# Four graph layers on one core: the second layer's small product taken with the aggregated chunk as the stationary operand, and two passes of the factor over pairs of turns

**Profiler page.** One profiled execution on the slowest core, in us unless ns is written; L12 is line 12 of the kernel. 1 busy time (PEld: TensorE's weight loads), 2 busy tenths in 40 slices (PEclk: granted clock), 3 DMA queues, 4 the chain that ended last, 5 costly groups with the idle time before them and its releaser, 6 DMA issues.

```text
span 1505.8 us, 23727 instructions
## 1 busy us (share of the span) xinstructions
PE 1256.7 (83%) x9199; PEld 914.5 (61%) x9199; DVE 1189.0 (79%) x1935; ACT 972.9 (65%) x1493; POOL 134.9 (9%) x93
## 2 busy tenths in 40 slices
PE   6999999999996899758887877499999995007997
PEld 5777777777775544342222222299999995006886
DVE  5787777777776123587888888899999998898994
ACT  6888888888885122266999999865665653631003
POOL 1000000000000000003444444200000000000000
PEclk9999999999998799967889899799999998558999
DMA  6555555555542000023343345777777761100001
GB/s 173 156 159 162 167 161 169 162 159 169 155 150 69 1 1 1 1 72 118 122 136 128 131 140 178 219 240 242 252 232 240 244 226 64 60 0 1 1 1 57
DMA packets 150706, 192.62 MB, mean 128 GB/s; under 512 B 9724, under 2 KB 121252, under 8 KB 150180
## 3 DMA queue, kind: packets, MB, share of 16 engines
q1 hardware_dynamic: 150404, 190.58, 39.2%
q0 software_dynamic: 192, 0.54, 0.1%
HBM read 147.02 MB, written 44.07 MB: 127 GB/s over the span
## 4 chain that ended last, share of the span: by engine, by line
PE 57%; DVE 16%; issue 11%; ACT 7%; POOL 7%; DMA 1%; SPq 1%; DVEq 0%; POOLq 0%; ACTq 0%
PE PS L676 14%; PE PS L866 11%; PE PS L649 9%; POOL arena L568 7%; PE PS L881 7%; PE PS L702 6%; PE PS L844 3%; DVE arena L1837 2%; DVE arena L1829 2%; PE PS L633 2%; PE PS L714 1%; DVE arena L1470 1%; DVE arena L1289 1%; DVE scal L1289 1%; DVE arena L1308 1%
## 5 line engine op out<-in xcount | busy, mean ns | idle before, releaser
L676 PE MATMUL PS<-A,arena 128*128 128x129 f32 x2048 | 260.2, 280 | 6.1 <-DVE arena L1470 6.0
L866 PE MATMUL PS<-T,arena 128*128 128x129 f32 x2048 | 245.4, 278 | 11.3 <-DVE arena L1837 11.2
L866 PEld LDWEIGHTS PS<-T,arena 128*128 128x128 f32 x2048 | 237.0, 193 | 14.3 <-issue 12.1
L676 PEld LDWEIGHTS PS<-A,arena 128*128 128x128 f32 x2048 | 238.8, 192 | 8.5 <-DVE arena L1470 6.0
L1191 ACT ACTIVATE arena<-arena,scal 128x512 f32<-128x512 f32 x256 | 170.7, 715 | 113.0 <-DVE arena L1829 112.8
L1470 DVE TENSOR_TENSOR arena<-arena,adjT 128x1024 f32<-128x1024 f32 x128 | 156.7, 1225 | 82.9 <-ACT arena L1018 82.5
L819 PE MATMUL PS<-T 128*128 128x512 f32 (+1 forms) x288 | 176.1, 697 | 53.6 <-DVE arena L1777 53.5
L649 PE MATMUL PS<-T 128*128 128x512 f16 x768 | 187.6, 381 | 0.0
L1460 DVE SCALAR_TENSOR_TENSOR arena<-arena,PS 128x1024 f32<-128x1024 f32 x128 | 156.3, 1221 | 19.5 <-PE PS L649 6.5
L1011 ACT ACTIVATE arena<-arena,scal 128x512 f32<-128x512 f32 x256 | 169.2, 710 | 0.0
L1837 DVE TENSOR_TENSOR arena<-arena,adjT 128x1024 f32<-128x1024 f32 x128 | 161.8, 1266 | 0.0
(11 more groups left out here) (191 smaller groups left out, 1600.0 us busy)
## 6 DMA issues: line engine op xcount, KB each, us to landing
arena<-in_adj_dram SPq DMA_DIRECT2D x128, 512.0 KB, 3.7
A<-factor SPq DMA_DIRECT2D x128, 512.0 KB, 4.5
factor<-arena SPq DMA_DIRECT2D x136, 256.0 KB, 2.5
arena<-row_scalar SPq DMA_DIRECT2D x14, 256.0 KB, 4.3
A<-in_x_dram SPq DMA_DIRECT2D x4, 512.0 KB, 6.1
x_spill<-A SPq DMA_DIRECT2D x1, 2048.0 KB, 7.5
h_spill<-arena SPq DMA_DIRECT2D x4, 512.0 KB, 4.2
T<-h_spill SPq DMA_DIRECT2D x4, 512.0 KB, 4.5
```

What stands on the lines that cost most here:

```text
L676: last = nc.tensor.matmul(out_group(c, k), ring[n % NR][:, at:at + P], X1[:, J, :], start=(J == 0 and k in (0, KT - 1)), stop=(J == NT - 1 ...
L866: last = nc.tensor.matmul(out2(c)[:, k // 2, k % 2, :], wbuf[n % NW][:, at:at + P], Trow1[:, J, :], start=(J == 0 and k % 2 == 0), stop=(J ...
```

**Timings so far.**

| what | before |
|---|---|
| time, median of 3 | 1505.45 us (1504.44 to 1507.68) |
| profiled execution: its own time, its span | 1507.8 us, 1505.8 us |
| mean granted TensorE clock | 0.914 |
| busy share of the span: TensorE, VectorE, ScalarE, GpSimd | 83%, 79%, 65%, 9% |
| 520 to 560 us (convolutions): TensorE, VectorE, ScalarE busy of 40 us; granted clock | 39.38, 9.00, 9.88; 1.00 |
| 760 to 800 us (factor): TensorE, VectorE, ScalarE, GpSimd busy of 40 us; granted clock | 33.42, 34.40, 38.99, 19.11; 0.86 |

**Computes.**

```python
def _L1_gnn_ref(x, adj, W1, b1, W2, b2, W3, b3):
    def _gcn(h, adj, W, b):
        return adj @ (h @ W) + b
    h = jax.nn.relu(_gcn(x, adj, W1, b1))       # F1 = 20
    h = jax.nn.relu(_gcn(h, adj, W2, b2))       # F2 = 20
    h = jax.nn.relu(_gcn(h, adj, W3, b3))       # D_OUT = 128
    return jax.nn.relu(h + x)
...
def logmap(p1, p2):                             # for all pairs of points
    sub = mobius_add(-p1, p2)
    sn = _norm(sub)
    return 2.0 / (sc * lambda_x(p1)) * artanh(sc * sn) * sub / sn
...
# --- layer 1 (adj_resnorm) ---
x = _layernorm(x + _L1_gnn_ref(x, adj, L1_gnn_W1, L1_gnn_b1, L1_gnn_W2, L1_gnn_b2, L1_gnn_W3, L1_gnn_b3), axis=-1)
# --- layer 2 (adj_resnorm) ---
x = _layernorm(x + _L2_gnn_ref(x, adj, L2_gnn_W, L2_gnn_b, L2_gnn_att_wl, L2_gnn_att_wr, L2_gnn_att_b), axis=-1)
```

**Change tried.** Two things change; the checkerboard of stored blocks is as before. In the second layer the 128 x 512 aggregated chunk becomes the stationary operand, in four tiles of 128 columns, and the small weights the moving one, so that the product comes out in rows. The copy out of PSUM scales the sum and sets one row to one (the bias of that pass is a column of the identity matrix), and the convolution's bias stands in the weight stack's row of that number. The relu moves to VectorE's split, or to the sum with x. ScalarE's relu, `to_rows` and its transposes are gone, and the order of the aggregations at a convolution's end is new. In the factor, the first Ln and the inverse root are taken once for a pair of turns over twice the width; the root and the last Ln stay one for each turn, and VectorE's order follows the pairs.

```diff
@@ -216,6 +215,7 @@
         fac = [area((32 + 4 * b) * KW, 4 * KW) for b in range(2)]
+        isq_two = [area((16 + 8 * b) * KW, 8 * KW) for b in range(2)]
         augS = A[:, 0:16, :].rearrange("p t f -> p (t f)").bitcast(BF16)
@@ -330,6 +330,12 @@
             return 16 * sum(1 if is_half(i) else 2 for i in range(n % 2, n, 2))
+        NPAIR = NFP // 2
+
+        def pair_part(p):
+
+            return isq_two[p % 2][:, 0:2 * CH + (CH if is_half(2 * p + 1) else 2 * CH)]
+
         def turn_part(buf, n):
@@ -345,9 +351,12 @@
             return sum(is_lower(i) for i in range(n))
-        BETA, NABS, ATTB, MU, SIG, S0, T0, T1, B1C, B2C, B3C, T2, NEGQ, BETAS = range(14)
+        BETA, NABS, ATTB, MU, SIG, S0, T0, T1, T2, NEGQ, BETAS = range(11)
         STACK_ROWS = [side * HW + part * F1 for side in range(2) for part in range(3)]
+        BIAS_ROW = 3 * F1
+        STACK_COLS = (slice(0, F1), slice(HW, HW + F1), slice(P, P + D))
+        WEIGHTS1 = 16 * (1 + 2 * len(STACK_ROWS) + 3)
         block = ctx.enter_context(nc.Block())
@@ -385,6 +392,9 @@
                         .then_inc(s["weights1_loaded"], 16)
+            for cols, v in zip(STACK_COLS, (b1, b2, b3)):
+                sp.dma_start(stack[BIAS_ROW:BIAS_ROW + 1, cols], v.rearrange("(a n) -> a n", a=1))\
+                    .then_inc(s["weights1_loaded"], 16)
             rows_flat = row_d.rearrange("t p -> (t p)")
@@ -708,52 +716,36 @@
                 half, F = c % 2, (D if l == 2 else F1)
-                wl = stack[:, (0, 64, 128)[l]:(0, 64, 128)[l] + F]
                 pe.wait_ge(s["agg_copied"], l * NCH + c + 1 + CREDIT)
-                pe.wait_ge(s["mixed_copied"], l * NCH + c + 1)
-                nc.tensor.matmul(PS[0:F, 2 + half, :], wl, agg_sb[half],
-                                 start=True, stop=True).then_inc(s["mixed_ready"], 1)
-
-            def to_rows(l, c):
-
-                half = c % 2
-                pe.wait_ge(s["mixed_copied"], l * NCH + c + 1 + CREDIT)
                 if l == 2:
...
                         pe.wait_ge(s["h3_read"], c - 3)
-                    for k in range(KT):
-                        last = nc.tensor.transpose(PS[:, 4 + c % 4, k * P:(k + 1) * P], tile_T(c * KT + k),
-                                                   ident[:, :])
-                    last.then_inc(s["h3_rows"], 1)
-                    return
-                pe.wait_ge(s["split_ready"], l * NCH + c + 1)
+                    bank = 4 + c % 4
+                else:
+                    pe.wait_ge(s["split_ready"], l * NCH + c + 1)
+                    bank = 4 + half
                 for k in range(KT):
-                    last = nc.tensor.transpose(PS[:, 4 + half, k * F1:(k + 1) * F1],
-                                               h_sb[half][0:F1, k * P:(k + 1) * P], ident[0:F1, 0:F1])
-                last.then_inc(s["t20_ready"], 1)
+                    last = nc.tensor.matmul(PS[:, bank, k * F:(k + 1) * F], agg_sb[half][:, k * P:(k + 1) * P],
+                                            stack[:, STACK_COLS[l]], start=True, stop=True)
+                last.then_inc(s["mixed_ready"], 1)
             pe.wait_ge(s["split_ready"], CREDIT)
+            agg(0, 0)
             for l in range(3):
                 if l == 0:
-                    agg(0, 0)
                     agg(0, 1)
-                mix(l, 0)
+                    mix(0, 0)
+                else:
+                    mix(l, 0)
                 for c in range(2, NCH):
                     agg(l, c)
-                    to_rows(l, c - 2)
                     mix(l, c - 1)
-
                 if l < 2:
-                    agg(l + 1, 0, range(0, 4))
-                to_rows(l, NCH - 2)
+                    agg(l + 1, 0, range(0, 5))
                 mix(l, NCH - 1)
                 if l < 2:
-                    agg(l + 1, 0, range(4, 6))
-                    agg(l + 1, 1, range(0, 5))
-                to_rows(l, NCH - 1)
-                if l < 2:
-                    agg(l + 1, 0, range(6, 7))
-                    agg(l + 1, 1, range(5, 7))
+                    agg(l + 1, 0, range(5, 7))
+                    agg(l + 1, 1, range(0, 7))
                     agg(l + 1, 0, range(7, 8))
@@ -1042,39 +1034,15 @@
             act.sem_inc(s["agg_copied"], CREDIT)
-            act.sem_inc(s["mixed_copied"], CREDIT)
-            for l in range(3):
-                if l == 2:
+            for i in range(3 * NCH):
+                if i == 2 * NCH:
                     sqrt("ss")
                     fn(S("y2"), S("y1"), ACT.Tanh)
-                F = D if l == 2 else F1
-                bias = par[0:F, (B1C, B2C, B3C)[l]:(B1C, B2C, B3C)[l] + 1]
-
-                def agg_copy(c, half):
-                    act.wait_ge(s["agg_ready"], l * NCH + c + 1)
-
-                    nc.scalar.copy(agg_sb[half], PS[:, half, :])\
-                        .then_inc(s["agg_copied"], 1)
-
-                def relu(c, half):
-                    act.wait_ge(s["mixed_ready"], l * NCH + c + 1)
-                    if l < 2:
-                        act.wait_ge(s["t20_ready"], l * NCH + c + 1)
-                        dst = h_sb[half][0:F, :]
-                    else:
-                        dst = T[:, bass.ds(c * CH, CH)]
-                    nc.scalar.activation(dst, PS[0:F, 2 + half, :], ACT.Relu, bias=bias)\
-                        .then_inc(s["mixed_copied"], 1)
-
-                agg_copy(0, 0)
-                with act.Fori(0, NCH // 2 - 1) as m:
-                    agg_copy(2 * m + 1, 1)
-                    relu(2 * m, 0)
-                    agg_copy(2 * m + 2, 0)
-                    relu(2 * m + 1, 1)
-                agg_copy(NCH - 1, 1)
-                relu(NCH - 2, 0)
-                relu(NCH - 1, 1)
+                act.wait_ge(s["agg_ready"], i + 1)
+                if i >= 2:
+                    act.wait_ge(s["mixed_ready"], i - 1)
+                nc.scalar.activation(agg_sb[i % 2], PS[:, i % 2, :], ACT.Identity, scale=1.0 / EDGE_PE,
+                                     bias=ident[:, BIAS_ROW:BIAS_ROW + 1]).then_inc(s["agg_copied"], 1)
             nc.scalar.preload_act_table_set("natural_log_exp_and_others")
@@ -1144,21 +1112,24 @@
             fn(S("y2"), S("y0"), ACT.Ln, scale=-1.0, bias=1.0)
-            def ln_square(n):
-
-                act.wait_ge(s["square_ready"], n + 1)
-                buf = turn_part(isq[n % NB], n)
-                nc.scalar.activation(buf, buf, ACT.Ln, bias=par[:, NEGQ:NEGQ + 1])\
+            def ln_square(p):
+
+                act.wait_ge(s["square_ready"], 2 * p + 2)
+                nc.scalar.activation(pair_part(p), pair_part(p), ACT.Ln, bias=par[:, NEGQ:NEGQ + 1])\
                     .then_inc(s["ln_square_ready"], 1)
-            def roots(n):
-
-                act.wait_ge(s["ln_square_ready"], n + 1)
+            def square_root(n):
+
+                act.wait_ge(s["ln_square_ready"], n // 2 + 1)
                 if n >= 2:
                     act.wait_ge(s["factor_ready"], n - 1)
-                buf = turn_part(isq[n % NB], n)
-                nc.scalar.activation(turn_part(root[n % 2], n), buf, ACT.Exp, scale=0.5).then_inc(s["root_ready"], 1)
-                nc.scalar.activation(buf, buf, ACT.Exp, scale=-0.5).then_inc(s["isq_ready"], 1)
+                nc.scalar.activation(turn_part(root[n % 2], n), turn_part(isq[n % NB], n), ACT.Exp, scale=0.5)\
+                    .then_inc(s["root_ready"], 1)
+
+            def inverse(p):
+
+                act.wait_ge(s["root_ready"], 2 * p + 2)
+                nc.scalar.activation(pair_part(p), pair_part(p), ACT.Exp, scale=-0.5).then_inc(s["isq_ready"], 1)
             def ln_sum(n):
@@ -1168,17 +1139,21 @@
             ln_square(0)
-            roots(0)
-            for n in range(NFP):
-                if n + 1 < NFP:
-                    ln_square(n + 1)
-                ln_sum(n)
-                if n == 6:
-                    act.wait_ge(s["scores_row"], 1)
-                    nc.scalar.copy(srow_sb[0:NT, :], PS[0:NT, 7, 0:P]).then_inc(s["scores_row"], 1)
-                    act.wait_ge(s["scores_row"], 2)
-                if n + 1 < NFP:
-                    roots(n + 1)
+            square_root(0)
+            square_root(1)
+            inverse(0)
+            for p in range(NPAIR):
+                ln_sum(2 * p)
+                ln_sum(2 * p + 1)
+                if p + 1 < NPAIR:
+                    ln_square(p + 1)
+                    square_root(2 * p + 2)
+                    if p == 2:
+                        act.wait_ge(s["scores_row"], 1)
+                        nc.scalar.copy(srow_sb[0:NT, :], PS[0:NT, 7, 0:P]).then_inc(s["scores_row"], 1)
+                        act.wait_ge(s["scores_row"], 2)
+                    square_root(2 * p + 3)
+                    inverse(p + 1)
             def sigmoids(n):
@@ -1517,12 +1492,11 @@
             def weight_stack():
-                dve.wait_ge(s["weights1_loaded"], 16 * (1 + 2 * len(STACK_ROWS)))
```

(65 more changed lines are left out.)

**Outcome.** The kernel now needs 1.4% less time.

| what | before | after |
|---|---|---|
| time, median of 4 | 1506.57 us (1504.44 to 1509.4) | 1486.36 us (1483.04 to 1488.31) |
| ratio after to before, 95% interval | | 0.9862 (0.9835 to 0.989) |
| profiled execution: its span | 1505.8 us | 1481.3 us |
| mean granted TensorE clock | 0.914 | 0.921 |
| convolutions: first aggregation to the last row statistic of the second layer | 131.5 us | 118.2 us |

The kernel is 20.2 us faster.

The account below looks back on a forecast made before the run. TensorE was taken as full in the convolutions (12, 4 and 2 us, together 18 us) and ScalarE in the factor (15 us); the sum of 33 us gave 1473 us, with 1462 to 1486 us holding it 8 times in 10.

Parts of the forecast that it names:

- That TensorE is full in the convolutions and the chunk's cost falls: Convolutions: four products at 0.75 us a chunk save 0.55 us on some 22 chunks, 12 us.
- That mixing the last chunk earlier hides the wait at the start of the third convolution, 4 us: Third convolution's start: mixing the last chunk ahead of most of the next aggregation hides about 4 us of the copy's wait.
- That the relu and the transposes leave the tail, 2 us: End of the convolutions: relu and transposes leave the tail, saving 2 us.
- That a merged pass saves the fixed part of a pass, 0.47 us a pair and 17 us in all: Factor, ScalarE: a pair saves the fixed 277 ns (Ln) and 192 ns (inverse) once, 0.47 us on 36 pairs, 17 us.
- That some of the waiting for GpSimd goes and the first pair starts later: Factor: some of ScalarE's 5.1 us of GpSimd waiting goes; first pair starts 2 to 3 us later; 15 us counted overall.
- The rival, that pairs would leave ScalarE waiting 1.5 us each: Factor: 36 waits cost 54 us against 35 us of savings, giving 1524 us; chance of slower by over 0.2%: 0.03.

**Why the prediction was right in its direction and too large in its size.**

The forecast was 1473 us, 33 us below the time before; measured were 1486.36 us, 20.2 us below the kernel before, 0.4 us above the upper end of the range of 1462 to 1486 us. The main cause of the measured gain is the second layer, where TensorE is full and a chunk's small product now costs it 1.00 us in place of 1.31 us: with this layer's change alone the kernel took 1494.28 us against 1506.93 us, 12.7 us less. The rest came from the factor (1497.32 us with its change alone), and there from the new order of ScalarE's and VectorE's work, not from the wider passes: with the order kept and the wider passes undone the kernel took 1483.80 us.

- **That TensorE is full in the convolutions and the chunk's cost falls: right, but the term was mis-sized.** The four products with the chunk as stationary operand were put at 0.75 us, from the fastest of an earlier product's instructions, halved to 0.09 us. They took 1.00 us in the first two convolutions and 1.09 us in the third. Their eight weight loads of 128 x 128 float32 took 0.97 us with 20 columns behind them and with 128, and started 0.11 us apart; the instructions of the earlier product started 0.11 us apart too where the granted clock was 1.00. So a chunk went from 1.31 to 1.00 us, not to 0.75. Between the first mixes of the first and second convolutions this gave 3.1 us (40.05 to 36.93 us); the same again in the second and seven chunks of 0.36 us in the third make 8.7 us in place of the forecast's 12. These parts are read from the two traces; only the layer as a whole was run alone.
- **That mixing the last chunk earlier hides the wait at the start of the third convolution, 4 us: right in the sum, in part by luck.** Between the first mixes of the second and third convolutions the time fell from 42.72 to 37.05 us, 2.6 us more than a convolution earlier. Ahead of the third convolution TensorE had been busy for 1.79 of 5 us, the granted clock of the next 6 us was 0.72, and 32 aggregations took 5.24 us; now it is busy for 5.60 of 6 us, the clock stays at 1.00, and they take 3.57 us. That is 1.7 us more, 4.3 us together; but this part is the clock's, which the forecast did not name.
- **That the relu and the transposes leave the tail, 2 us: right in direction, and less.** From the third convolution's first mix to the last row statistic the time fell from 39.6 to 34.2 us; 2.5 us of these 5.4 us are the chunks and 1.7 us the clock, which leaves 1.2 us. The first 64 aggregations, which start at a granted clock of 0.50, took 0.9 us longer in this profile (9.17 and 10.03 us to the first mix; the six profiles have 9.0 to 10.0); so the convolutions gave 13.3 us where 18 us were forecast.
- **That a merged pass saves the fixed part of a pass, 0.47 us a pair and 17 us in all: wrong; this is the step that failed.** The fixed part was taken from durations at two widths (1135 against 706 ns, 1040 against 616 ns), and ScalarE's new pair was put at 7.9 us. But back to back the passes overlapped: a turn's four durations add up to 4.17 us, and a turn took 3.87 us, so that the old pair took 7.74 us already. From start to start a half-wide root (an Exp, as the inverse is) took 0.52 us and a full one 0.94 to 0.95 us, a half-wide first Ln 0.61 us and a full one 1.04 us, which leaves 0.1 and 0.18 us of fixed part: 0.28 us a pair, 10 us for 36 pairs and not 17 us. And the merged passes lose about all of it again, a cost that the forecast put at nothing, since the first root now waits for the Ln just ahead of it and the inverse for the root just ahead of it: on single passes those two waits alone raised the pair from 7.71 to 7.97 us, the factor's stage (first square to last product) from 274.1 to 284.2 us and the time from 1483.80 to 1491.17 us. So a pair of merged passes took 7.68 us, one of single passes in the same order 7.71 us, and one of the kernel before 7.74 us; the stage with merged passes took 275.1 us. The Trainium skill, "ScalarE: Activation LUTs", section "What ACT_TABLE_LOAD costs", states that back-to-back activations overlap by about 93 ns; the 0.05 to 0.1 us seen in the trace agree.
- **That some of the waiting for GpSimd goes and the first pair starts later: right, and it was the factor's main gain.** ScalarE's seven waits for GpSimd, together 6.6 us, fell to one of 0.7 us; in the order of pairs with single passes there are none, those for VectorE fell from 5.1 to 3.5 us, and the stage took 274.1 us against 282.6 us before. With the merged passes it took 275.1 us. The first product came 14.3 us after the first square in place of 10.9 us, 3.4 us later, where 2 to 3 us were forecast. The forecast left 15 us for the factor; it gave 7.5 us.
- **The rival, that pairs would leave ScalarE waiting 1.5 us each: did not come.** After the change ScalarE waited only three times in the stage: 0.7 us for the first squares, 3.0 us for the first pair's sum, and 1.4 us for a product that VectorE made only after the small steps of the scores.

**What to carry to other kernels.**

On an engine that is nearly full, price an instruction by the distance of starts, not by its duration: the part of a duration that overlaps the next instruction is not there to be saved. Before two passes are merged, look at what the merged one will wait for; a wait on the instruction just ahead, on the same engine, loses that overlap again (0.11 to 0.13 us each here). And do not price a matmul with a narrow moving operand by its columns alone: with 128 x 128 float32 stationary the eight loads of a chunk took 0.97 us with 20 columns and with 128, and the chunk 1.00 and 1.09 us.

**What the runs showed of the hardware.**

TensorE's clock does not rise and fall at the same place in every execution of the same code. The 32 transposes and 64 products ahead of the first convolution, 96 instructions, took 17.44 us at a granted clock of 0.60 in the kernel before and 14.66 us at 0.73 in the kernel after. Rows of that stretch, before and then after (columns as above):

```profile
482.87:500.31 17.44, 17.43 (x96) 17.31 (x96) 0.00 (x0) 3.73 (x2) 0.00 (x0) 0.60 0.00 1
```

```profile
482.87:497.53 14.66, 14.65 (x96) 14.38 (x96) 0.00 (x0) 3.73 (x2) 0.00 (x0) 0.73 0.00 1
```

TensorE was full in both, and the change is not the reason: in the run with single passes and the two waits, whose code up to there is that of the kernel after, the same 96 instructions took 17.44 us at 0.60. In stretches of one microsecond the granted clock is above 0.50 (1.2 GHz) only from 488 to 492 us before and from 487 to 494 us after, and it falls back to 0.50 with TensorE busy without a gap. What makes it rise and fall there is not known. The first aggregation began at 500.5, 501.7, 503.8 and 504.9 us in the four profiles whose code is the same up to there. Differences of two spans of less than about 4 us are therefore read stage by stage here.
